# Head attention: one VectorE subtraction for two groups, six probability buffers, scores four groups ahead

**Profiler page.** The page is one execution under the profiler, slowest core; times in us unless marked ns, Lnnn a source line. Parts: engine busy times, 40 slices in busy tenths (PEclk is TensorE's granted clock), DMA queues, the critical chain, the costliest instruction groups (busy, mean ns, idle before and its releaser), DMA issues. The chain is left out here.

```text
span 2800.2 us, 80544 instructions
## 1 busy us (share of the span) xinstructions
PE 2083.1 (74%) x26686; PEld 1429.1 (51%) x26687; DVE 2126.0 (76%) x3051; ACT 1524.8 (54%) x1982; POOL 879.8 (31%) x1020
## 2 busy tenths in 40 slices
PE   4639999999999999999864089033986049999972
PEld 3325555555555555555453077011765039999961
DVE  4979999999999999999977056578887434444433
ACT  5348888888888888888832022012541323333321
POOL 2640111011101111111114734743113854545446
PEclk8869999999999999999975599556995569999985
DMA  1001111111111111111122344300000921111114
GB/s 72 0 24 30 30 30 24 28 30 29 24 28 30 28 25 29 30 26 26 26 64 65 130 146 147 101 29 1 0 0 3 329 71 52 46 45 52 45 58 149
DMA packets 235070, 147.07 MB, mean 53 GB/s; under 512 B 151872, under 2 KB 214416, under 8 KB 234768
## 3 DMA queue, kind: packets, MB, share of 16 engines
q1 hardware_dynamic: 201520, 92.48, 12.7%
q0 software_dynamic: 12288, 33.57, 3.7%
q10 hardware_dynamic: 21216, 20.45, 2.1%
HBM read 70.52 MB, written 51.64 MB: 44 GB/s over the span
## 5 line engine op out<-in xcount | busy, mean ns | idle before, releaser
L567 DVE TENSOR_TENSOR plow<-prob 128x1024 f16<-128x1024 f32 x1024 | 1195.7, 1239 | 4.2 <-ACT prob L482 4.2
L482 ACT ACTIVATE prob<-scores 128x1024 f32<-128x1024 f32 x1024 | 1028.4, 1028 | 135.7 <-PE scores L611 92.3
L624 PEld LDWEIGHTS outp<-vs,prob 128*128 128x128 bf16 x8192 | 525.0, 98 | 516.8 <-issue 498.9
L624 PE MATMUL outp<-vs,prob 128*128 (+1 forms) x8192 | 639.6, 194 | 72.6 <-DVE plow L567 37.0
L626 PE MATMUL outp<-vs,plow 128*128 (+1 forms) x8192 | 633.4, 193 | 0.0
L611 PE MATMUL scores<-qT,kT 128*128 (+1 forms) x2048 | 611.6, 380 | 16.0 <-issue 6.8
L626 PEld LDWEIGHTS outp<-vs,plow 128*128 128x128 f16 x8192 | 535.6, 97 | 2.3 <-issue 0.6
L436 POOL TENSOR_TENSOR osum<-osb 128x128 f32<-128x128 f32 x64 | 85.6, 1337 | 1047.9 <-DVE rec L573 1047.9
L1319 ACT ACTIVATE m1ehf<-m1eph,m1eb1c 128x256 f32<-128x256 f32 x312 | 144.3, 474 | 269.7 <-PE m1eph L1275 269.4
L1381 POOL TENSOR_TENSOR m1ehl<-m1ehf,m1ehh 128x256 f16<-128x256 f32 x312 | 211.6, 709 | 219.0 <-DVE m1ehh L1350 219.0
L1275 PE MATMUL m1eph<-m1exT,m1w 128*128 128x256 f16 x1872 | 212.1, 274 | 0.2 <-DVE m1exT L1344 0.2
(11 more groups left out here) (339 smaller groups left out, 3220.8 us busy)
## 6 DMA issues: line engine op xcount, KB each, us to landing
m1estg<-in_L_ffn_W_dram SPq DMA_DIRECT2D x16, 1024.0 KB, 8.1
sorted_rows<-zero SPq DMA_DIRECT2D x64, 156.0 KB
m0exr<-sorted_rows SPq DMA_DIRECT2D x39, 256.0 KB, 2.7
expert_rows<-m0eyo ACTq DMA_DIRECT2D x39, 256.0 KB, 2.4
m1exr<-sorted_rows SPq DMA_DIRECT2D x39, 256.0 KB, 3.2
expert_rows<-m1eyo ACTq DMA_DIRECT2D x39, 256.0 KB, 3.7
staged<-qk SPq DMA_DIRECT2D x73, 128.0 KB, 2.5
tok<-in_x_dram SPq DMA_DIRECT2D x4, 1024.0 KB, 9.9
```

The lines of the kernel that those rows point to most:

```text
L482: act.activation(prob[g % PBUF][:, :], scores[g % 2][:, :], ACT.Exp, scale=1.0 / (QK_SCALE * QK_SCALE)).then_inc(prob_ready, 1)
L567: dve.tensor_tensor(l[:, :], p[:, :], high(p), ALU.subtract).then_inc(low_ready, 1)
L624: pe.matmul(to, high(prob[g % PBUF])[:, cols], v, start=(g == 0 and i == 0 and j == 0), stop=False, skip_group_check=True)
```

**Starting point.**

- median of three runs: 2826.76 us
- profiled execution, its own time: 2801.92 us
- its span: 2800.2 us
- VectorE busy: 2126.0 us (76%)
- PE busy: 2083.1 us (74%)
- ScalarE busy: 1524.8 us (54%)
- the subtraction (L567), 1024 of them: 1195.7 us busy, 1239 ns each
- the exponential (L482), 1024 of them: 1028.4 us busy, 1028 ns each
- VectorE in subtractions, 240 to 1380 us: 1139.2 us of 1140, granted PE clock 1.00

**Computes.**

```python
q = _l2norm(q)                      # (b, heads, 4096, 32)
k = _l2norm(k)
attn = jnp.einsum('bhsd,bhtd->bhst', q, k) * temperature[None]
attn = jax.nn.softmax(attn, axis=-1)
out = jnp.einsum('bhst,bhtd->bhsd', attn, v)
```

**Change tried.** There are six probability buffers instead of four, laid side by side in one tensor, and likewise six for the low parts. VectorE waits for two exponentials and subtracts both groups with one instruction of 2048 columns. PE waits for it ahead of every second group's products. PE issues the scores four groups ahead. Since 16 groups do not divide by six, `REUSE[g]` holds how many groups back buffer `g % 6` was last used: 4 for groups 0 to 3, 10 for groups 4 and 5, 6 for the others. To make room in SBUF, the rows of shift values and of zeros that DMAs copy out are stored narrower and broadcast by the DMA.

```diff
-PBUF = 4
-LOOK = 3
+PBUF = 6
+LOOK = 4
+REUSE = [min(d for d in range(1, NGRP + 1) if (g - d) % NGRP % PBUF == g % PBUF) for g in range(NGRP)]
...
-        shift_rows = sb("shift_rows", [P, HEADS, CHUNK], F16)
-        prob = [sb(f"prob{i}", [P, GC], F32) for i in range(PBUF)]
-        plow = [sb(f"plow{i}", [P, GC], F16) for i in range(PBUF)]
+        shift_rows = sb("shift_rows", [P, HEADS, SHIFT_W], F16)
+        probs = sb("probs", [P, PBUF, GC], F32)
+        plows = sb("plows", [P, PBUF, GC], F16)
+        prob = [probs[:, i, :] for i in range(PBUF)]
+        plow = [plows[:, i, :] for i in range(PBUF)]
...
-                    act.wait_ge(prob_used, n + 1)
-                    act.activation(prob[g % PBUF][:, :], scores[g % 2][:, :], ACT.Exp,
+                    act.wait_ge(prob_used, n + 1 + PBUF - REUSE[g])
+                    act.activation(prob[g % PBUF], scores[g % 2][:, :], ACT.Exp,
...
-                dve.wait_ge(prob_ready, c * NGRP + g + 1)
-                p, l = prob[g % PBUF], plow[g % PBUF]
-                dve.tensor_tensor(l[:, :], p[:, :], high(p),
-                                  ALU.subtract).then_inc(low_ready, 1)
+                dve.wait_ge(prob_ready, c * NGRP + g + 2)
+                both = slice(g % PBUF, g % PBUF + 2)
+                p = probs[:, both, :].rearrange("p a n -> p (a n)")
+                l = plows[:, both, :].rearrange("p a n -> p (a n)")
+                dve.tensor_tensor(l, p, high(p), ALU.subtract).then_inc(low_ready, 1)
...
-                for g in range(NGRP):
+                for g in range(0, NGRP, 2):
                     low(c, g)
-                    if before and g == 5:
+                    if before and g == 4:
                         invert(c - 1)
...
-                pe.wait_ge(low_ready, c * NGRP + g + 1)
+                if g % 2 == 0:
+                    pe.wait_ge(low_ready, c * (NGRP // 2) + g // 2 + 1)
```

More of the change, by code:

```diff
@@ L370, in attention @@
         ZP = ROWS // (HEADS * NCH * ZROWS)
+        SHIFT_W = 64
         assert ZP * ZROWS * HEADS * NCH == ROWS
         def high(p):
-            return p[:, :].bitcast(BF16).rearrange("p (n two) -> p n two", two=2)[:, :, 1]
+            return p.bitcast(BF16).rearrange("p (n two) -> p n two", two=2)[:, :, 1]
         qT = sb("qT", [P, 2 * S], F16)
@@ L381, in attention @@
         staged = [sb(f"staged{u}", [P, GT, 4 * DH], F16) for u in range(2)]
-        shift_rows = sb("shift_rows", [P, HEADS, CHUNK], F16)
-        prob = [sb(f"prob{i}", [P, GC], F32) for i in range(PBUF)]
-        plow = [sb(f"plow{i}", [P, GC], F16) for i in range(PBUF)]
+        shift_rows = sb("shift_rows", [P, HEADS, SHIFT_W], F16)
[3 more added lines that the diff above has]
+        plow = [plows[:, i, :] for i in range(PBUF)]
         shift = sb("shift", [P, HEADS], F32)
         warm = sb("warm", [P, 1], F32)
-        zero = sb("zero", [P, ZROWS, 2 * D], F16)
+        zero = sb("zero", [P, 1, 2 * D], F16)
         osb = sb("osb", [P, SPT, VN], F32)
@@ L510, in place @@
                 sp.dma_start(kT[2 * DH:3 * DH, k_cols], halves[u][3 * DH:4 * DH, :]).then_inc(placed[u], 16)
-                sp.dma_start(kT[3 * DH:4 * DH, k_cols], shift_rows[3 * DH:4 * DH, ds(h % HEADS, 1), :].squeeze(1)
+                sp.dma_start(kT[3 * DH:4 * DH, k_cols].rearrange("p (a b) -> p a b", b=SHIFT_W),
+                             shift_rows[3 * DH:4 * DH, ds(h % HEADS, 1), :].broadcast_to([DH, CHUNK // SHIFT_W, SHIFT_W])
                              ).then_inc(placed[u], 16)
@@ L518, in zero_rows @@
                 sp.dma_start(sorted_dram[ds(c * ZP * ZROWS, ZP * ZROWS), :].rearrange("(p a) c -> p a c", a=ZROWS),
-                             zero[0:ZP, :, :]).then_inc(zeroed, 16)
+                             zero[0:ZP, :, :].broadcast_to([ZP, ZROWS, 2 * D])).then_inc(zeroed, 16)
             stage(0, 0)
@@ L526, in _ @@
                 stage(j + 2, j % 2)
-                sp.dma_start(kT[3 * DH:4 * DH, j * CHUNK:(j + 1) * CHUNK], shift_rows[3 * DH:4 * DH, 0, :]
+                sp.dma_start(kT[3 * DH:4 * DH, j * CHUNK:(j + 1) * CHUNK].rearrange("p (a b) -> p a b", b=SHIFT_W),
+                             shift_rows[3 * DH:4 * DH, 0:1, :].broadcast_to([DH, CHUNK // SHIFT_W, SHIFT_W])
                              ).then_inc(placed_shift, 16)
@@ L555, in _ @@
             dve.tensor_scalar(shift_rows[3 * DH:4 * DH, :, :], shift[3 * DH:4 * DH, :].unsqueeze(2)
-                              .broadcast_to([DH, HEADS, CHUNK]), QK_SCALE, None, ALU.mult).then_inc(shift_set, 1)
+                              .broadcast_to([DH, HEADS, SHIFT_W]), QK_SCALE, None, ALU.mult).then_inc(shift_set, 1)
             def take_turned(turn, u):
```

**Predicted.** VectorE was taken to set the pace through head attention: 8 pairs of 2.36 us, with reciprocal and 0.3 us of delays, make 19.3 against 18.66 us; +0.64 us x 64 chunks = +41 us, giving 2868 us, range 2815 to 2905.

**Effect.** The kernel now needs 0.93% more time.

The changed kernel takes 2852.74 us (median of four runs, 2851.17 to 2853.65) against 2825.88 us of the kernel before in the same comparison: a ratio of 1.0093, interval 1.0075 to 1.011, so about 27 us slower. The profiled execution of before (2801.92 us) was quicker than all its timed runs, and what it saves lies behind the attention; the two spans, 2800.2 and 2851.1 us, therefore overstate the loss. In the profiles the subtractions of the head attention run from 199.0 us to the start of the last one at 1394.7 before, and from 199.6 to 1426.2 after; with the last one's own length that is 32 us more.

What follows compares the result with a forecast made beforehand.

Steps and rivals of the forecast that it cites:

- The direction and the mechanism: Whole kernel: 41 us slower, as PE waits for a whole pair; chance 0.66 of slower by over 0.2%.
- saving: VectorE, head attention: one subtraction for two groups costs 2.25 us instead of 2.34, at best 46 us less.
- the chain through PE: From pair through PE's products and scores, then ScalarE's exponential, to pair after next: 4.63 to 4.83 us for two pairs.
- the break in the ring: At each chunk's start: first four exponentials wait for products only four groups back, estimated 0.5 us late.
- the delays on top of it: In each chunk: late first exponentials and ScalarE's two copies, together 0.3 us net.
- the reciprocal: VectorE, counted in each chunk's sum: a reciprocal of four columns held the engine for 0.09 us.
- ScalarE's two copies: In each chunk, between exponentials: one costs about 0.5 us, and they fall into a chain without slack.
- The rival,: Head attention: wake-ups short enough that VectorE stays back to back, about 2795 us; chance of faster by over 0.2%: 0.23.

**Why the prediction came out as it did.**

The prediction was 2868 us, 41 us slower than before, and the kernel came out 27 us slower, 2852.74 us, inside the range of 2815 to 2905. The direction and the mechanism held; sizes in the sum did not, and two of their errors cancelled.

**The main cause of the loss is shown.** It is the pair's coarser hand-over: PE, and through it ScalarE, get nothing until two groups are subtracted. With single subtractions put back and everything else of the change kept, the kernel took 2821.37 us against 2823.14 of before (ratio 0.9991). The pairing brings a saving and two costs, each measured by the time of a chunk of 16 groups, 18.70 us before and 19.19 after. Two further versions are compared with them. In both the six buffers go round without a break (an unbroken ring), for which the loops are six chunks long; their chunks are read away from the loops' turns (undisturbed).

| per chunk | us | x 64 | measured by |
|---|---|---|---|
| the pair when nothing makes VectorE wait | 18.70 to 18.15: -0.55 | -35 | buffers in an unbroken ring, scores five groups ahead, median of its undisturbed chunks |
| the chain through PE | 18.15 to 18.71: +0.56 | +36 | the same ring, scores four ahead, likewise |
| the break in the ring | 18.71 to 19.19: +0.48 | +31 | the changed kernel itself |

The chain eats the saving, and the break at the chunk's start is what makes the kernel slower: the sum, +0.5 us a chunk or 32 us, stands against 27 us in the timed runs. The saving is read from stretches of a trace: no kernel with pairs was faster as a whole than the one before. The two with the unbroken ring took 2869.8 us (scores four ahead) and 2845.1 us (five ahead), since PE stood for 3 to 5 us at each turn of their longer loops and, in the second, ScalarE four times for 4.7 us behind a GpSimd addition that VectorE had kept out.

**The saving was on the path, but sized too large.** The prediction took 0.09 us of each subtraction as fixed, 46 us in all, because a reciprocal of four columns had held VectorE for 0.09 us. By the starts in the traces, subtractions of 1024 columns follow each other every 1.135 us and those of 2048 every 2.20, so the pair saves 0.07 us, 0.55 us a chunk and 35 us in all. The mean spacing of 1.17 us from which the prediction took its price per column also held two subtractions in each chunk that GpSimd's work stretched to 1.477 us and about 1.42. The Trainium skill, in "VectorE: DVE Perf Modes", the section on the TRN2 errata, gives VectorE 58 cycles at 0.96 GHz plus one per element, from SBUF to SBUF with no speed-up mode; an estimate from that page is 1.13 us for 1024 and 2.19 us for 2048 columns. The spacings of 1.135 and 2.20 us agree with it; the recorded durations, 1.21 and 2.28 us, are 0.08 us longer, as each overlaps the next.

**The chain through PE was right.** The prediction said that the scores of group n+5 stand behind the products of group n in PE's order, that these now wait for the pair, and that the pair after next waits for exponential n+5: 4.63 to 4.83 us for two pairs. In the changed kernel PE woke 0.14 us after a pair's end, products took 0.49, scores to exponential 0.63, and the next such pair started 2.32 us after the end of the first: 4.60 us with its own 2.28. Two pairs back to back take 4.40. That this wait sets the time shows in the total of a version with 18 groups a chunk (four key tiles counted twice), where the ring has no break: with the scores four groups ahead it took 2968.02 us, with them five ahead 2927.33, 40.7 us less from that alone.

**The break was right and about as large as said.** Because 16 groups don't divide by six buffers, the exponentials at a chunk's start wait for products only four groups back. The prediction said 0.5 us late in each chunk; the pair of groups 0 and 1 starts 2.69 us after the one before it where 2.21 is back to back, and without the break a chunk is 0.48 us shorter. The total agrees: the version with 18 groups would have taken about 3006 us had its chunk been 9/8 of the changed kernel's, and took 2968.02.

**The term that was mis-sized is the sum of the chain and of the delays on top of it.** The prediction took 2.36 us for every pair, 18.9 us, added the reciprocal and then 0.3 us net for the break and ScalarE's two copies together: 19.3 us a chunk. The pairs were set too dear: without the break a chunk of 18.71 us is four turns of 4.61, another 0.16 us for the subtractions that GpSimd's work stretched, and about 0.1 us by a copy, and the reciprocal adds nothing. The delays were set too cheap: the break alone cost 0.48 us. Of the copies one, that of the turned inputs, held an exponential back by 0.1 us in each chunk, and the other held back nothing. So 0.4 us too much for pairs and reciprocal and 0.3 too little for the delays made 19.3 against a measured 19.19, which was luck. The chunk before, 18.66 in the prediction, is 18.70.

**The rival,** wake-ups so short that VectorE stays back to back and the time falls to about 2795 us, did not happen: the wake-up was short, 0.14 us, but the chain was still 0.20 us too long for two pairs.

**What to carry to other kernels.**

Before fusing two instructions to save their fixed part, write down the loop that runs through the other engines' issue order and compare it with the fused instruction's own time: here 4.60 us against 4.40 turned a saving of 35 us into nothing. Look-ahead and ring length belong together: with an unbroken ring (18 groups a chunk) one more group of look-ahead brought 41 us, while with a ring that breaks at each chunk the same line took the kernel from 2853 to 3141 us. An experiment with longer loops is to be read from its undisturbed stretches, since the loops can cost more than the effect looked for. Look also for what the waits of a kernel hide: two errors of 0.3 to 0.4 us a chunk cancelled here, and only the starts of single instructions showed it.

**What the hardware showed that was not expected.**

GpSimd's small addition in each chunk took twice as long beside the longer subtractions. GpSimd's addition and the subtraction of VectorE behind it, first in the kernel before, then in the changed kernel, and last the subtraction in a version whose six buffers go round without a break, with scores five groups ahead, where VectorE never waited:

```profile
804.49 1.35 POOL L436 TENSOR_TENSOR osum<-osb 128x128 f32<-128x128 f32 x1 [16.01 <-DVE rec L573]
805.45 1.48 DVE L567 TENSOR_TENSOR plow<-prob 128x1024 f16<-128x1024 f32 x1
```

```profile
802.75 2.56 POOL L440 TENSOR_TENSOR osum<-osb 128x128 f32<-128x128 f32 x1 [14.23 <-DVE rec L580]
805.02 2.44 DVE L575 TENSOR_TENSOR plows<-probs 128x2048 f16<-128x2048 f32 x1
```

```profile
861.97 2.54 DVE L581 TENSOR_TENSOR plows<-probs 128x2048 f16<-128x2048 f32 x1
```

The addition started beside a subtraction and ended about 0.3 us after that one's end in the first two kernels. The subtraction behind it was stretched: by 0.27 us in the kernel before (1.48 us where the others take 1.21), and by 0.27 too with long subtractions that never waited (2.54 where the others take 2.28). In the changed kernel it was only 0.14 (2.44 where 2.29 is usual), because VectorE began that pair 0.11 us late, waiting for its exponential. So the stretching is no saving of the pair: it is 0.47 us a chunk, with that of a second GpSimd instruction, at either length. The Trainium skill, "SBUF — State Buffer", Terms, says of the port pair that the two share that it is "Lock-allocated, exclusive, held for the full instruction"; the timelines agree with that, as the addition ended after a subtraction's end and not beside it.

A long run of subtractions can also keep GpSimd out altogether. In four chunks of that last version the addition took 15.6 us; GpSimd and VectorE in one of them:

```profile
565.10 15.62 POOL L445 TENSOR_TENSOR osum<-osb 128x128 f32<-128x128 f32 x1 [17.87 <-DVE rec L586]
564.93 15.48 DVE L581 TENSOR_TENSOR plows<-probs 128x2048 f16<-128x2048 f32 x7
```

It ended 0.3 us after the last of seven subtractions, at 580.72, and only then could ScalarE go on; the chunk took 21.36 us instead of 18.15. Why the addition got no turn between two of them here, and did in the other chunks, was not tried.

In the kernels with loops of six chunks PE stood for 3 to 5 us at a new turn, 3.63 us in one turn, with no semaphore to wait for, and not at the turns of the loop of two chunks. Between 320 and 1300 us the trace of the first shows 143 transfers of kind "instruction", 16 KB each, and that of the changed kernel none. Whether these loads hold PE was not tried.
